# Mirrored pairs of query blocks in three buffers, and an output projection in three rounded passes

## The chip, the cores and the metric

One NeuronCore of one Trainium2 chip runs the whole kernel in one launch. The metric is the device time of a launch in microseconds (us); lower is better. The engines are named as the profile names them: PE is TensorE (matmuls), PEld its weight loads, DVE is VectorE, ACT is ScalarE, POOL is GpSimd, and SP (SyncE) issues the DMAs.

## The reference

The input x has 8 batch elements of 1024 tokens with 256 features. There are 16 heads of 64, a latent of 64 from which keys and values are made, and a branch of three linear layers with a tanh. Everything is float32.

```python
xn = layernorm(x)                                  # over the 256 features, eps 1e-5
q = einsum('bld,dhk->blhk', xn, Wq)                # 16 heads of 64
latent = einsum('bld,dc->blc', xn, Wkv_down)       # 64 numbers per token
k = einsum('blc,chk->blhk', latent, Wk_up)
v = einsum('blc,chk->blhk', latent, Wv_up)
attn = softmax(where(causal, einsum('bqhd,bkhd->bhqk', q, k) / sqrt(64), lowest))
y = einsum('bhqk,bkhd->bqhd', attn, v)
out = x + einsum('bqhd,hdo->bqo', y, Wout) + tanh(xn @ weight @ aux_weight1 @ aux_weight2 + bias)
```

## The kernel before, in words

**Folded weights.** A first part of the program (first_plan) loads and folds weights: Wq with Wk_up (wqk, so that queries meet the latent directly), Wv_up with Wout (wvo), and the three weights of the tanh branch (wff). Where products must be exact enough but cheap, an operand is split into a rounded part (hi, type fp32r) and a residual (lo), and three products hi·hi, hi·lo, lo·hi are summed; three_passes does this (its line is 814). The output projection O is not of this kind: it multiplies plain f32 tiles (line 911).

**Units and steps.** The work of a batch element is 16 units: a block of 128 queries (0 to 7) with an octet of heads (8 of 16). A unit of block i has i + 1 steps, one for each key block, its own block first. 8 elements have 128 units and 576 steps. Before, the units of an octet come in two segments, blocks 3, 7, 4, 0 and then 5, 6, 2, 1 (SEGMENT_BLOCKS).

**What a step and a unit do.** MAX products (line 874) make scores of a head, queries by keys, in one of three PSUM banks; DVE takes row maxima of them (lines 1088, with the causal mask, and 1093). MT turns a unit's maxima, ACT negates them, a DMA places them as one more row of q_lo. ST (lines 843 and 846, two matmuls of 512 columns for four heads) makes scores again, keys by queries, less the maxima, in one of two banks; ACT applies exp into one of seven slots of probs (line 1010). POOL masks the diagonal block and adds up exps (lines 1213, 1225). PV (line 860) multiplies the exps with the latent and accumulates the unit in one bank, in batches of up to four steps that end where a unit ends; ACT copies the sum to y (line 1019). R (line 901) adds the sums of exp over the partitions; a DMA gathers them, DVE takes the reciprocal (RC, line 1104), two DMAs spread it over the partitions of norm, and NM (line 1110) multiplies y by it into norm. O then projects norm with wvo in two halves (O0 and O) of two matmuls, and DVE adds the result to acc; after the second octet acc is stored.

**Queries.** A query item Q makes a pair of heads for the four blocks of a segment: two halves of three products of 512 columns. ACT rounds it to q_hi (line 1064), DVE makes q_lo (line 1196), two DMAs copy q_hi to the other half of the partitions. Two buffers of four blocks are used in turn, so the queries of a segment are made during the segment before it, four items per 18 steps. F makes the tanh branch of a block in six products of 256 columns (line 814 too); T, K, KN turn the normalised x of the next element and make its keys and latents.

**The order.** The order of all engines is one list. The class Order goes through time with tables of durations (PE_TIME, ACT_TIME, DVE_TIME, LANDING), holds when each engine and bank would be free, and places on PE what is ready and due; ST has priority where ACT is idle. Each engine then runs the items of the list that concern it, in that order, and waits on semaphores. ACT, DVE, POOL and SP thus are queues in which an item that waits holds what stands behind it.

```python
elif kind in ("O0", "O"):
    if kind == "O0":
        p1_ready()
        pe.wait_ge(y_normal, key + 1)
    for j in (0, 1) if kind == "O0" else (2, 3):
        last = nc.tensor.matmul(p1_bank[:, 0:D], norm[:, key % Y_SLOTS, j * P:(j + 1) * P],
                                wvo[:, octet_of(key) * PAIRS + j, :], ...)
```

## Time and profile before

| | us |
|---|---|
| runs | 2114.27, 2118.16, 2122.21 (median 2118.16) |
| the profiled execution | 2116.38 |
| its span, first to last instruction | 2114.6 |
| PE busy | 2042.4, 97% |
| DVE busy | 1501.8, 71% |
| POOL busy | 1319.9, 62% |
| ACT busy | 1044.1, 49% |

Busy time is the time in which an engine has at least one instruction under way. Matmuls overlap in the records: the next begins before the last has ended, so a group's mean duration is longer than what one of them takes of the stream; the distance from start to start or from end to end is read from the timeline. The clock column of a stretch is the granted share of TensorE's full clock. The tables of waits tell which engine sat idle until which instruction of another released it.

### The profile page before, as it was taken

What the parts mean: (1) busy time and instruction counts of PE and PEld (TensorE: products, weight loads), DVE (VectorE), ACT (ScalarE), POOL (GpSimd) and SP (SyncE); (2) the same over time, 40 slices, a digit from 0 to 9 for tenths busy, and PEclk for the clock granted to TensorE, in tenths of its full rate; (3) what the DMA queues carried; (4) which work ended last, traced back from release to release, by engine and by line L of the source; (5) the groups of instructions that cost most, each with busy time, mean ns of one, the idle gap of its engine ahead of it and who ended that gap; (6) DMA issues with size and microseconds to landing.
All of it is one profiled execution on the core that took longest, in us unless ns stands there. A gap on an engine that the chain in (4) does not pass through costs nothing.

```text
span 2114.6 us, 32583 instructions
## 1 busy us (share of the span) xinstructions
PE 2042.4 (97%) x9912; PEld 1265.4 (60%) x9912; DVE 1501.8 (71%) x3743; ACT 1044.1 (49%) x1947; POOL 1319.9 (62%) x1163
## 2 busy tenths in 40 slices
PE   6999999999999999999999999999999999999997
PEld 5655666656666566656565656665666556666654
DVE  5868766787677776777676776778757687677662
ACT  4544554545545454544554545455554445545443
POOL 0666666666667565665666666667666566666765
PEclk9999999999999999999999999999999999999999
DMA  3111111211112111111111111111111111111111
GB/s 109 26 36 51 31 45 43 55 37 38 43 36 59 42 36 41 40 48 44 34 49 39 52 34 39 46 42 51 29 49 47 36 50 31 44 52 36 32 31 41
DMA packets 66999, 91.18 MB, mean 43 GB/s; under 512 B 12304, under 2 KB 33680, under 8 KB 66832
## 3 DMA queue, kind: packets, MB, share of 16 engines
q1 hardware_dynamic: 66832, 89.11, 15.3%
q8 instruction: 86, 1.41, 0.3%
q14 instruction: 81, 0.66, 0.1%
HBM read 45.55 MB, written 8.91 MB: 26 GB/s over the span
## 4 chain that ended last, share of the span: by engine, by line
PE 72%; DVE 16%; issue 4%; DMA 2%; ACT 2%; SPq 1%; POOL 0%; POOLq 0%; DVEq 0%
PE ps L860 20%; PE ps L874 12%; PE ps L843 10%; PE ps L911 10%; PE ps L846 9%; PE ps L814 8%; DVE maxima L1093 3%; PE ps L901 3%; DVE ps L1088 2%; DVE norm L1110 2%; DVE xn L1172 2%; DVE rows L1104 1%; DVE q_lo L1196 1%; DMA rows<-norm 1%; ACT q_hi L1064 1%
## 5 line engine op out<-in xcount | busy, mean ns | idle before, releaser
L1225 POOL TENSOR_TENSOR p_sum<-p_sum,probs 128x512 f32<-128x512 f32 x672 | 867.6, 1316 | 326.3 <-ACT probs L1010 325.5
L1010 ACT ACTIVATE probs<-ps 128x512 f32<-128x512 f32 x1152 | 673.2, 597 | 494.3 <-PE ps L846 467.1
L1088 DVE CUSTOM_DVE_ANT_0 ps<-ps,causal 128x256 f32<-128x256 f32 (+3 forms) x1024 | 495.5, 502 | 215.3 <-PE ps L874 206.5
L860 PE MATMUL ps<-probs,latent 128*64 128x512 f32 x2304 | 541.1, 601 | 0.0
L843 PE MATMUL ps<-q_hi,k_hilo 128*128 128x512 f32 x1152 | 499.4, 434 | 9.3 <-ACT probs L1010 9.1
L874 PE MATMUL ps<-k_hilo,q_hi 128*128 128x512 f32 (+3 forms) x1536 | 481.4, 368 | 19.1 <-DVE maxima L1088 11.0
L1093 DVE TENSOR_REDUCE maxima<-ps 128x1 f32<-128x512 f32 x512 | 351.4, 686 | 158.9 <-PE ps L874 156.7
L846 PE MATMUL ps<-q_lo,k_ones 65*128 65x512 f32 x1152 | 456.0, 396 | 0.0
L874 PEld LDWEIGHTS ps<-k_hilo,q_hi 128*128 128x128 f32 x1536 | 277.6, 189 | 176.2 <-issue 55.4
L1225 POOL TENSOR_TENSOR p_sum<-probs 128x512 f32<-128x512 f32 x224 | 292.2, 1321 | 131.5 <-ACT probs L1010 130.6
L1213 POOL TENSOR_SCALAR_AFFINE_SELECT probs<-probs 128x512 f32<-128x512 f32 x256 | 162.9, 639 | 316.3 <-ACT probs L1010 314.8
L860 PEld LDWEIGHTS ps<-probs,latent 128*64 128x64 f32 x2304 | 153.7, 136 | 277.2 <-issue 240.0
L911 PE MATMUL ps<-wvo,norm 128*128 128x256 f32 x1024 | 267.3, 388 | 15.7 <-DVE norm L1110 15.0
L843 PEld LDWEIGHTS ps<-q_hi,k_hilo 128*128 128x128 f32 x1152 | 217.2, 189 | 82.1 <-ACT probs L1010 47.1
L846 PEld LDWEIGHTS ps<-q_lo,k_ones 65*128 65x128 f32 x1152 | 217.5, 189 | 27.1
L911 PEld LDWEIGHTS ps<-wvo,norm 128*128 128x128 f32 x1024 | 188.0, 191 | 65.4 <-issue 28.9
L1196 DVE TENSOR_TENSOR q_lo<-ps,q_hi 64x512 fp32r<-64x512 f32 x256 | 175.6, 686 | 33.8 <-ACT q_hi L1064 31.5
L1031 ACT ACTIVATE norm<-ps 128x256 f32<-128x256 f32 x128 | 49.2, 385 | 258.1 <-PE ps L901 258.1
L1064 ACT ACTIVATE q_hi<-ps 64x512 fp32r<-64x512 f32 x256 | 151.7, 593 | 47.8 <-PE ps L814 42.1
L1019 ACT ACTIVATE y<-ps 128x512 f32<-128x512 f32 x128 | 76.6, 598 | 179.5 <-PE ps L860 179.3
L1110 DVE TENSOR_TENSOR norm<-y,norm 128x512 f32<-128x512 f32 x128 | 130.4, 1019 | 33.6 <-DMA norm<-recips 33.0
L1104 DVE RECIPROCAL rows<-rows 8x128 f32<-8x128 f32 x128 | 120.7, 943 | 40.2 <-DMA rows<-norm 36.8
(93 smaller groups left out, 1488.5 us busy)
## 6 DMA issues: line engine op xcount, KB each, us to landing
q_hi<-q_hi SPq DMA_DIRECT2D x256, 128.0 KB, 2.3
norm<-recips SPq DMA_DIRECT2D x256, 128.0 KB, 2.9
x_in<-in_L_attn_x_bld SPq DMA_DIRECT2D x8, 1024.0 KB, 5.5
out_x<-acc SPq DMA_DIRECT2D x64, 128.0 KB, 1.7
q_lo<-rows SPq DMA_DIRECT2D x128, 4.0 KB
rows<-norm SPq DMA_DIRECT2D x128, 4.0 KB
recips<-rows SPq DMA_DIRECT2D x128, 4.0 KB
probs<-in_L_attn_Wq SPq DMA_DIRECT2D x1, 1024.0 KB, 8.0
```

Source lines behind the costliest of these rows:

```text
L843: nc.tensor.matmul(bank, k_hilo[par][:, blk], q_hi[seg][:, g:OCTET:2, columns(unit)], start=True, stop=False)
L846: nc.tensor.matmul(bank, k_ones[par][:, blk], q_lo[seg][:, g:OCTET:2, columns(unit)], start=False, stop=True).then_inc(st_full, 1)
L860: last = nc.tensor.matmul(y_bank[g * LATENT:(g + 1) * LATENT, :], latent[par][:, key_block(unit, s), :], probs[:, t % PT_SLOTS, g * BANK:( ...
L874: nc.tensor.matmul(max_bank[n_max % MAX_BANKS][:, 0:w], q_hi[seg % 2][:, h, columns(unit)], k_hilo[par][:, k0:k0 + w], start=True, stop=Tr ...
L911: last = nc.tensor.matmul(p1_bank[:, 0:D], norm[:, key % Y_SLOTS, j * P:(j + 1) * P], wvo[:, octet_of(key) * PAIRS + j, :], start=(j == 0) ...
L1010: nc.scalar.activation(probs[:, t % PT_SLOTS, g * BANK:(g + 1) * BANK], st_bank[(2 * t + g) % ST_BANKS], ACT.Exp).then_inc(exp_done, 1)
L1064: nc.scalar.activation(q_hi[seg % 2][rows, 2 * j + g, :], p0_bank[rows, :], ACT.Copy).then_inc(p0_hi, 1)
L1088: nc.vector.tensor_tensor_reduce(bank, bank, causal[:, BANK - w:BANK], 1.0, LOWEST, ALU.add, ALU.max, maxima[:, unit % 4, h, 0:1]).then_in ...
L1093: nc.vector.tensor_reduce(maxima[:, unit % 4, h, 1:2], bank, AX.X, ALU.max).then_inc(max_free, 1)
L1110: nc.vector.tensor_tensor(norm[:, slot, :], y[:, slot, :], norm[:, slot, :], ALU.mult).then_inc(y_normal, 1)
L1196: last = nc.vector.tensor_tensor(q_lo[seg % 2][0:LATENT, 2 * j + g, :], p0_bank[rows, :], q_hi[seg % 2][rows, 2 * j + g, :].bitcast(F32), ...
L1225: nc.gpsimd.tensor_tensor(sums, other, probs[:, slot, part], ALU.add).then_inc(pool_done, 1)
```

## The change

**Order.** The eight blocks are paired with their mirror images: (3, 4), (2, 5), (1, 6), (0, 7). A pair with one octet is a half of 9 steps; the halves of a pair with octet 0 and octet 1 follow one another. q_hi and q_lo hold two blocks of an octet in each of three buffers instead of four blocks in each of two, and the queries of a half are made two halves ahead. A query item now makes four heads for two blocks: each of its halves is six products of 256 columns, and its two copies move the same bytes in pieces of 1 KB instead of 2 KB per partition.

**Output projection.** NM writes into y. A new item HI (ACT) rounds y to split_hi, a new item LO (DVE) subtracts to split_lo, and O is twelve products in two halves by three_passes, with wvo_hi and wvo_lo. There are two slots of the split; HI waits for the O of two units before. The residual wvo_lo is made in the first part by four subtractions on DVE.

**Banks.** Each kind of product has banks by name (HOMES), the same eight as before, and the semaphores that free a bank are separate ones. R's copy waits for the NM of three units before instead of its O.

**Times of the order.** O, NM, FA, LN4 get other durations, HI and LO get entries, LEAD goes from 12 to 11 steps (maxima ahead of scores), the margin of 300 ns before a PV batch is placed instead of waiting goes to 0, and the margin for an idle ACT from 300 to 100 ns.

The core of the diff:

```diff
-SEGMENT_BLOCKS = [[3, 7, 4, 0], [5, 6, 2, 1]]
-PLACE = {0: 0, 3: 1, 4: 2, 7: 3, 1: 0, 2: 1, 5: 2, 6: 3}
+HALF_BLOCKS = [(3, 4), (2, 5), (1, 6), (0, 7)]
...
-ST_BANKS, PT_SLOTS, Y_SLOTS, SUM_SLOTS = 2, 7, 3, 2
+PT_SLOTS, Y_SLOTS, SPLIT_SLOTS, SUM_SLOTS, Q_BUFS = 7, 3, 2, 2, 3
+HOMES = {"ST": (0, 1), "MAX": (2, 3, 4), "Y": (5,), "P0": (6,), "P1": (7,)}
...
-PE_TIME = {"ST": (462, 665), "PV": (846, 1070), "R": (462, 680), "MT": (60, 330), "O0": (864, 1100),
-           "O": (864, 1100), "F": (708, 920), "T": (440, 660), "K0": (693, 900), "K": (693, 900),
+PE_TIME = {"ST": (462, 665), "PV": (846, 1070), "R": (462, 680), "MT": (60, 330), "O0": (693, 900),
+           "O": (693, 900), "F": (708, 920), "T": (440, 660), "K0": (693, 900), "K": (693, 900),
            "KN": (900, 1100), "Q0": (693, 900), "Q": (693, 900)}
...
-            "FT": (420, 470), "T": (510, 650), "K": (1180, 1300),
+            "FT": (420, 470), "HI": (510, 650), "T": (510, 650), "K": (1180, 1300),
...
-            "F": (390, 520), "FA": (700, 950), "RC": (970, 1050), "NM": (750, 900),
-            "LN0": (800, 900), "LN1": (3000, 3200), "LN4": (700, 1300)}
+            "F": (390, 520), "FA": (850, 950), "RC": (970, 1050), "NM": (1140, 1200), "LO": (1140, 1200),
+            "LN0": (800, 900), "LN1": (3000, 3200), "LN4": (1300, 1500)}
...
-LEAD = 12
+LEAD = 11
...
-        self.f = [(b * STEPS + s * SEG_STEPS + 3 * k + 1, (b, i)) for b in range(batches)
-                  for s in range(2) for k, i in enumerate(SEGMENT_BLOCKS[s])]
-        self.x_at = [(b * STEPS + 2 * SEG_STEPS - 4, b + 1) for b in range(batches - 1)]
+        self.f = [(b * STEPS + 3.5 * n + 1, (b, HALF_BLOCKS[n // 2][n % 2])) for b in range(batches)
+                  for n in range(BLOCKS)]
+        self.x_at = [(b * STEPS + STEPS // 2 - 6, b + 1) for b in range(batches - 1)]
...
+            if half < HALVES - 2 or b + 1 < self.batches:
+                out += [(t + 0.2 + 1.5 * j, "Q", (ahead, j)) for j in range(2)]
...
-        return max(at, self.p1_free) if u < Y_SLOTS or u - Y_SLOTS in self.out else 1e12
+        return max(at, self.earliest("P1")) if u < Y_SLOTS or u - Y_SLOTS in self.normal else 1e12
...
-            if not found or min(found, key=lambda c: c[0])[0] > max(now, self.sum_ready()) + 300:
+            if not found or min(found, key=lambda c: c[0])[0] > max(now, self.sum_ready()):
...
-            idle_act = self.free["ACT"] < now + 300
+            idle_act = self.free["ACT"] < now + 100
...
-        q_hi = [sb(f"q_hi{i}", [P, OCTET, HALF], F32R) for i in range(2)]
-        q_lo = [sb(f"q_lo{i}", [LATENT + 1, OCTET, HALF], F32R) for i in range(2)]
+        q_hi = [sb(f"q_hi{i}", [P, OCTET, 2 * P], F32R) for i in range(Q_BUFS)]
+        q_lo = [sb(f"q_lo{i}", [LATENT + 1, OCTET, 2 * P], F32R) for i in range(Q_BUFS)]
...
+        split_hi = sb("split_hi", [P, SPLIT_SLOTS, BANK], F32R)
+        split_lo = sb("split_lo", [P, SPLIT_SLOTS, BANK], F32R)
...
-        wvo = sb("wvo", [P, HEADS // 2, D])
+        wvo_hi = sb("wvo_hi", [P, HEADS // 2, D], F32R)
+        wvo_lo = sb("wvo_lo", [P, HEADS // 2, D], F32R)
...
+            elif what == "fold wvo":
+                for n, bank in enumerate((5, 7, 6)):
+                    dve.wait_ge(w_copied, 14 + n)
+                    nc.vector.tensor_tensor(wvo_part(wvo_lo, n), ps[:, bank, :],
+                                            wvo_part(wvo_hi, n).bitcast(F32),
+                                            ALU.subtract).then_inc(w_split, 1)
...
                 elif kind in ("O0", "O"):
 
                     if kind == "O0":
-                        p1_ready()
-                        pe.wait_ge(y_normal, key + 1)
-                    for j in (0, 1) if kind == "O0" else (2, 3):
-                        last = nc.tensor.matmul(p1_bank[:, 0:D], norm[:, key % Y_SLOTS, j * P:(j + 1) * P],
-                                                wvo[:, octet_of(key) * PAIRS + j, :],
-                                                start=(j == 0), stop=(j == PAIRS - 1))
+                        p1_bank = take_bank("O", key)
+                        pe.wait_ge(norm_lo, key + 1)
+                    p1_bank = ps[:, bank_of["O", key], :]
+                    slot, first = key % SPLIT_SLOTS, octet_of(key) * PAIRS
+                    last = three_passes(
+                        p1_bank[:, 0:D],
+                        lambda a, j: (split_hi, split_lo)[a][:, slot, j * P:(j + 1) * P],
+                        lambda b, j: (wvo_hi, wvo_lo)[b][:, first + j, :],
+                        chunks=(0, 1) if kind == "O0" else (2, 3), of=PAIRS)
                     if kind == "O":
                         last.then_inc(p1_full, 1)
...
-                    seg, j = key
-                    at = (seg % SEGMENTS // 2 * PAIRS + j) * P
-                    last = three_passes(p0_bank, lambda a, c: (wqk_hi, wqk_lo)[a][:, c, at:at + P],
-                                        lambda b, c: x_blocks((xT_hi, xT_lo)[b], c, seg),
-                                        chunks=[0 if kind == "Q0" else 1])
+                        take_bank("Q", key)
+                    half, jj = key
+                    p0_bank = ps[:, bank_of["Q", key], :]
+                    part = 0 if kind == "Q0" else 1
+                    at = (octet_of(2 * half) * PAIRS + 2 * jj + part) * P
+                    last = three_passes(p0_bank[:, part * 2 * P:(part + 1) * 2 * P],
+                                        lambda a, c: (wqk_hi, wqk_lo)[a][:, c, at:at + P],
+                                        lambda b, c: x_blocks((xT_hi, xT_lo)[b], c, half))
...
-                        act.wait_ge(y_normal, unit - Y_SLOTS + 1)
-                    nc.scalar.activation(y[:, unit % Y_SLOTS, :], y_bank, ACT.Copy).then_inc(y_copied, 1)
+                        act.wait_ge(norm_lo, unit - Y_SLOTS + 1)
+                    nc.scalar.activation(y[:, unit % Y_SLOTS, :], ps[:, bank_of["Y", unit], :],
+                                         ACT.Copy).then_inc(y_copied, 1)
...
                     if key >= Y_SLOTS:
-                        act.wait_ge(p1_full, count.p1("O", key - Y_SLOTS) + 1)
...
+                        act.wait_ge(y_normal, key - Y_SLOTS + 1)
...
+                elif kind == "HI":
+                    act.wait_ge(y_normal, key + 1)
+                    if key >= SPLIT_SLOTS:
+                        act.wait_ge(p1_full, count.p1("O", key - SPLIT_SLOTS) + 1)
+                    nc.scalar.activation(split_hi[:, key % SPLIT_SLOTS, :], y[:, key % Y_SLOTS, :],
+                                         ACT.Copy).then_inc(norm_hi, 1)
...
-                    nc.vector.tensor_tensor(norm[:, slot, :], y[:, slot, :], norm[:, slot, :],
+                    nc.vector.tensor_tensor(y[:, slot, :], y[:, slot, :], norm[:, slot, :],
                                             ALU.mult).then_inc(y_normal, 1)
+                elif kind == "LO":
+                    slot = key % SPLIT_SLOTS
+                    dve.wait_ge(norm_hi, key + 1)
+                    nc.vector.tensor_tensor(split_lo[:, slot, :], y[:, key % Y_SLOTS, :],
+                                            split_hi[:, slot, :].bitcast(F32),
+                                            ALU.subtract).then_inc(norm_lo, 1)
...
+                    even, odd = slice(4 * jj, 4 * jj + 4, 2), slice(4 * jj + 1, 4 * jj + 4, 2)
+                    buf = q_hi[half % Q_BUFS]
+                    sp.dma_start(buf[low, even, :].bitcast(F32),
+                                 buf[top, even, :].bitcast(F32)).then_inc(q_twice[half % Q_BUFS][jj], 16)
+                    sp.dma_start(buf[top, odd, :].bitcast(F32),
+                                 buf[low, odd, :].bitcast(F32)).then_inc(q_twice[half % Q_BUFS][jj], 16)
```

## Rows read from the trace of the kernel before

**Rows 1.** the page, part 1: engine, busy us (share of the span), instructions

```profile
PE 2042.4 (97%) x9912; PEld 1265.4 (60%) x9912; DVE 1501.8 (71%) x3743; ACT 1044.1 (49%) x1947; POOL 1319.9 (62%) x1163
```

**Rows 2.** the page, part 4: the chain that ended last, share of the span

```profile
PE 72%; DVE 16%; issue 4%; DMA 2%; ACT 2%; SPq 1%; POOL 0%; POOLq 0%; DVEq 0%
```

**Rows 3.** stretches: us, busy of PE, PEld, DVE, ACT, POOL, clock, DMA, GB/s

```profile
300.00:560.00 260.00, 254.37 (x1240) 157.12 (x1236) 188.49 (x471) 130.58 (x245) 166.91 (x146) 1.00 0.15 42
...
2080.00:2114.60 34.60, 24.03 (x102) 13.35 (x97) 7.95 (x11) 8.46 (x16) 12.50 (x12) 0.85 0.13 39
```

**Rows 4.** waits of PE: us in total, times, longest

```profile
PE ps L911 <- DVE norm L1110: 15.0, 19, 4.2
PE ps L874 <- DVE maxima L1088: 11.0, 19, 0.9
PE ps L843 <- ACT probs L1010: 9.1, 26, 0.6
PE ps L814 <- DVE q_lo L1196: 7.0, 7, 1.0
```

**Rows 5.** waits of all engines: the weight loads' rows

```profile
PEld ps L874 <- DVE maxima L1088: 46.6, 100, 1.4
PEld ps L874 <- DVE maxima L1093: 22.4, 41, 1.0
PEld ps L843 <- ACT probs L1010: 47.1, 158, 1.1
```

**Rows 6.** timeline of PE (start us, us, what): a half of O between scores

```profile
614.48 0.39 PE L846 MATMUL ps<-q_lo,k_ones 65*128 65x512 f32 x1
614.72 1.03 PE L911 MATMUL ps<-wvo,norm 128*128 128x256 f32 x4
615.39 0.59 PE L843 MATMUL ps<-q_hi,k_hilo 128*128 128x512 f32 x1
```

**Rows 7.** timeline of PE: three query products of 512 columns, and the next product

```profile
606.75 0.39 PE L814 MATMUL ps<-xT_hi,wqk_hi 128*128 128x512 f32 x1
...
607.44 0.28 PE L874 MATMUL ps<-k_hilo,q_hi 128*128 128x256 f32 x1
```

**Rows 8.** timeline of PE: six products of F, and the next score product

```profile
601.77 0.28 PE L814 MATMUL ps<-wff_hi,xT_hi 128*128 128x256 f32 x1
...
602.49 0.44 PE L843 MATMUL ps<-q_hi,k_hilo 128*128 128x512 f32 x1
```

**Rows 9.** timeline of all engines: a weight load in F

```profile
601.77 0.19 PEld L814 LDWEIGHTS ps<-wff_lo,xT_hi 128*128 128x128 f32 x1
```

**Rows 10.** groups on ACT (count, busy us, mean ns, idle before): copy of y

```profile
L1019 ACT ACTIVATE y<-ps 128x512 f32<-128x512 f32 x128 | 76.6, 598 | 179.5 <-PE ps L860 179.3
```

**Rows 11.** groups on DVE: a MAX reduction, NM, the normalisation of x

```profile
L1093 DVE TENSOR_REDUCE maxima<-ps 128x1 f32<-128x512 f32 x512 | 351.4, 686 | 158.9 <-PE ps L874 156.7
L1110 DVE TENSOR_TENSOR norm<-y,norm 128x512 f32<-128x512 f32 x128 | 130.4, 1019 | 33.6 <-DMA norm<-recips 33.0
L1172 DVE TENSOR_SCALAR xn<-x_in,mean_var,ln 128x256 f32<-128x256 f32 x64 | 57.1, 935 | 0.6 <-PE ps L930 0.3
```

**Rows 12.** timeline of the end: NM alone, and two O at the end

```profile
2099.18 0.69 DVE L1110 TENSOR_TENSOR norm<-y,norm 128x512 f32<-128x512 f32 x1
...
2100.01 3.75 PE L911 MATMUL ps<-wvo,norm 128*128 128x256 f32 x8 [4.25 <-DVE norm L1110]
...
2104.28 3.78 PE L911 MATMUL ps<-wvo,norm 128*128 128x256 f32 x8 [0.51 <-DVE acc L1119]
```

**Rows 13.** timeline of PE: a PV batch and the product behind it

```profile
627.29 1.19 PE L860 MATMUL ps<-probs,latent 128*64 128x512 f32 x4
628.40 0.50 PE L874 MATMUL ps<-k_hilo,q_hi 128*128 128x512 f32 x1
```

**Rows 14.** DMA issues (count, KB each, us to landing): the query copies

```profile
q_hi<-q_hi SPq DMA_DIRECT2D x256, 128.0 KB, 2.3
```

**Rows 15.** groups on POOL: the sums of exp

```profile
L1225 POOL TENSOR_TENSOR p_sum<-p_sum,probs 128x512 f32<-128x512 f32 x672 | 867.6, 1316 | 326.3 <-ACT probs L1010 325.5
```

More of the change, by code:

```diff
@@ L163, in after, with earliest, takes, leaves @@
         self.later.sort(key=lambda item: item[0])
+    def earliest(self, home):
+        return min(self.bank_free[b] for b in HOMES[home])
+    def takes(self, home, kind, key):
+        bank = min(HOMES[home], key=lambda b: self.bank_free[b])
+        self.bank[kind, key] = bank
+        self.bank_free[bank] = 1e12
+    def leaves(self, kind, key, when):
+        self.bank_free[self.bank[kind, key]] = when
     def flush(self):
@@ L169, in flush @@
             if kind in ("QL", "TL", "KL"):
-                self.p0_free = self.run("DVE", when, DVE_TIME[kind])
-                if kind == "TL":
-                    self.turned_x[key] = self.p0_free
+                self.leaves(kind[0], key, self.run("DVE", when, DVE_TIME[kind]))
+                self.split[kind, key] = self.free["DVE"]
             elif kind == "FT":
@@ L197, in flush @@
             elif kind == "NM":
+                self.multiplied[key] = self.run("DVE", when, DVE_TIME[kind])
+                if key < SPLIT_SLOTS or key - SPLIT_SLOTS in self.out:
+                    self.after(self.multiplied[key], "HI", key)
+            elif kind == "HI":
+                self.after(self.run("ACT", when, ACT_TIME[kind]), "LO", key)
+            elif kind == "LO":
                 self.normal[key] = self.run("DVE", when, DVE_TIME[kind])
@@ L274, in place_max @@
         self.plan.append(("MAX", self.maxima[self.n_max]))
+        self.takes("MAX", "MAX", self.maxima[self.n_max])
         slot = max(0.42 * w + 16, 112)
@@ L281, in place_max @@
         self.max_free.append(self.run("DVE", end, (dve, dve + (180 if whole else 130))))
+        self.leaves("MAX", self.maxima[self.n_max], self.max_free[-1])
         self.n_max += 1
@@ L308, in place_f @@
         self.n_f += 1
-        self.p1_free = self.run("DVE", self.on_pe("F", ready), DVE_TIME["F"])
-        self.after(self.p1_free, "FT", key)
+        self.takes("P1", "F", key)
+        end = self.run("DVE", self.on_pe("F", ready), DVE_TIME["F"])
+        self.leaves("F", key, end)
+        self.after(end, "FT", key)
     def place_r(self, ready):
@@ L315, in place_r @@
         self.plan.append(("R", u))
-        self.p1_free = self.run("ACT", self.on_pe("R", ready), ACT_TIME["R"])
-        self.after(self.p1_free, "RG", u)
+        self.takes("P1", "R", u)
+        end = self.run("ACT", self.on_pe("R", ready), ACT_TIME["R"])
+        self.leaves("R", u, end)
+        self.after(end, "RG", u)
     def place_p0(self, ready):
@@ L439, in body_plan @@
 def body_plan(batches):
-    return Order(batches).build()
+    order = Order(batches)
+    plan = order.build()
+    return plan, order.bank
 def first_plan():
@@ L485, in of, with residual @@
         return self.at[kind, kind, key]
+    def residual(self, kind, key):
+        return self.at["split", kind, key]
     def p0(self, kind, key):
@@ L1273, in sync_program @@
                                  ).then_inc(x_loaded, 16)
-            for j in range(PAIRS):
-                sp.wait_ge(q_twice[j], 32 * sum(k == "Q" and key[1] == j for k, key in plan))
+            for i in range(Q_BUFS):
+                for j in range(2):
+                    uses = sum(k == "Q" and key[0] % Q_BUFS == i and key[1] == j for k, key in plan)
+                    if uses:
+                        sp.wait_ge(q_twice[i][j], 32 * uses)
             turned = sum(k == "MT" for k, _ in plan)
@@ L1280, in sync_program, with run @@
             if outputs:
-                for s in range(2):
-                    sp.wait_ge(stored[s], 16 * outputs // 2)
-        def run(plan, p0_banks, load=None, make_constants=None):
+                for s in range(BLOCKS // 2):
+                    sp.wait_ge(stored[s], 16 * outputs // (BLOCKS // 2))
+        def run(plan, bank_of, load=None, make_constants=None):
             with nc.Block() as block:
```

393 lines of the change are left out of this document (221 added, 172 removed).

## Prediction

> **What bounds the kernel now.** I read the page from the top. TensorE (PE) is busy 97% of the span, VectorE (DVE) 71%, GpSimd (POOL) 62%, ScalarE (ACT) 49% [rows 1]; the chain that ended last lies 72% on PE, 16% on DVE, 2% on ACT [rows 2]. Then the stages: a steady stretch of 260 us has PE busy for 254.37 us at full granted clock, and only the last 35 us are at 0.85 [rows 3]. So the time is the sum of what PE streams plus the gaps in that stream, and the question for every edit is whether it shortens the stream, or makes PE wait. PE's busy share hides small gaps, because matmuls overlap in the records. I therefore take costs from the spacing of starts or ends in the timeline, and gaps from the tables of waits. Behind DVE the PE itself idles 15.0 us (output projection O waits for the normalised rows), 11.0 us (maximum products MAX wait for a bank) and 7.0 us (queries Q wait for their residual); behind ACT 9.1 us (scores ST wait for exp) [rows 4]. Its weight loads, which run ahead of the matmuls and partly lie under them, wait 46.6 and 22.4 us for the maxima and 47.1 for exp [rows 5].
>
> **Output projection: cheaper on PE.** Before, a unit needs two halves of two f32 products 128x256, which the trace records as four matmuls per half. A score product ends at 614.48 + 0.39 = 614.87, four records of O follow, and the next score product ends at 615.39 + 0.59 = 615.98 [rows 6]. Between them lie 1.11 us, of which 0.233 belong to that score product (three of 512 columns take 0.69 us [rows 7], so one 0.23), so a half takes 0.87 us of stream and a unit 1.74. After, a half is six rounded (fp32r) products of 256 columns. The trace has exactly this shape, six in a row with a weight load each: the tanh branch F starts at 601.77 and the next score product at 602.49, so six take 0.72, one 0.12 [rows 8]. A unit then takes 1.44. Saved: 0.30 us in each of 128 units = **-38 us**, all of it on the path.
>
> **Queries: a little dearer.** Six products of 512 columns become twelve of 256 for the same columns. Three of 512 span 606.75 to 607.44 = 0.69 [rows 7], so an item costs 1.38; twelve of 256 cost 1.44 by [rows 8]. That is +0.03 to +0.06 in 128 items; I take 0.03, since the rounded 256 spacing of 0.12 is the upper side of 0.11 to 0.13 in the six: **+4 us** (0 to +8).
>
> **Weight loads double beside that.** Here lies the one thing that could undo both numbers. A weight load is recorded with 0.19 us [rows 9], longer than the 0.12 spacing of [rows 8], so in F the loads lie under the running products: the spacing decides. The Trainium skill, "TensorE: Matmul & The Clock Gate", section "Part 3: Packing small matmuls — row/col tiling", says that a weight load overlaps products in flight only when it goes to another row group; here all use the full array, and the rule would put load and product behind one another. By this rule O would get dearer and not cheaper; the trace disagrees, with 0.12 per load and product. I keep it as a rival, priced from rows below.
>
> **New work on ACT and DVE.** Each unit gets HI (an ACT copy of 128x512, nearest row 598 ns [rows 10]) and LO (a DVE subtraction of two SBUF tiles of 128x512; nearest row the normalisation NM, 1019 ns mean [rows 11], 0.69 when alone at the end [rows 12]). That is 128 x 0.60 = 77 us for ACT (1044 to 1121) and 128 x 1.02 = 130 us for DVE (1502 to 1632, about 78% of the new span). They are no stream of PE; they cost what PE waits for. How much of DVE's work reaches PE today: 15.0 + 11.0 + 7.0 = 33 us of 1501.8, 2.2%; with the weight loads' waits, 69 us more, 6.8% [rows 1, 4, 5]. ACT: 9.1 to 56.2 of 1044.1, 0.9% to 5.4%. At these shares the new work costs 2.9 to 8.9 + 0.7 to 4.2 = 3.6 to 13 us; **+7 us**, near the lower half, because the loads' waits lie partly under products. The waits themselves: HI waits on ACT for NM and for the O of two units before, and behind it in ACT's queue stand exps and copies of y, for which ST and PV wait; LO waits on DVE for HI, and behind it stand MAX reductions, whose three banks cover about 3 x 0.69 us (a reduction's mean [rows 11]). O waits for LO instead of NM: 1.6 us later per unit, which stays off the path as long as PE has scores and maxima to place; its cover is that O is picked only when due.
>
> **The order of units and the third query buffer.** Units now come in mirrored pairs of nine steps, and queries are made two pairs ahead instead of one segment ahead. The products (ST, PV, MAX, sums R, turns MT) are the same in number and shape. Batches of PV end at unit ends as before, with the same unit lengths, so I keep their count; a batch more costs the change of tile, 0.2 us on leaving (a PV batch ends at 628.48, the next product at 628.90, where 0.23 is its own [rows 13]) and, I estimate, as much on entering, so 16 batches more or fewer are 6 us either way. The planned DVE times come nearer to the trace: NM 750 to 1140 against 1019, the normalisation of x 700 to 1300 per two instructions against 2 x 935 [rows 11]. The plan missed 0.27 x 128 + 1.17 x 32 = 72 us of DVE work, and at the shares above that is 2 to 5 us of gaps. With queries made earlier, part of the 7.0 us behind the residual goes too. I take **-7 us** (0 to -33, all that PE idles behind DVE). What is late next where a MAX no longer waits is the exp behind ST, as the table of waits has it.
>
> **SyncE's queue.** The two DMAs of a query item move the same 128 KB in pieces half as long; they land in 2.3 us now [rows 14] and are wanted some five steps later than they are issued, so 0. HI and LO issue no DMA. The gather of the sums is moved ahead of O (R waits for NM, no longer for O of three units before), and the MT row, the reciprocals and the stores keep their mutual order on SP: 0.
>
> **Start and end.** Two of the first four query items move from the start into the steady part: 0 in sum. Four DVE residuals of the folded output weight, 0.69 each, of which the last stands behind the last ACT copy: **+1 us**. At the end, the O of three units stand in a row now, the first two 3.75 and 3.78 us long at the lowered clock [rows 3, 12]. In the new order the last unit has eight steps, and the two O before it fall under those: -7.5. Against this POOL sets the pace of those steps, 2 x 1.32 us each [rows 15], where PE needs about 1.8 (two ST of 0.47, one PV of 0.86), 0.8 x 7 = +6, and HI and LO add 1.3. Together **0** (-8 to +7).
>
> **Sum.** The profiled execution took 2116.4 us, of it 2114.6 in the span; the median of the three runs is 2118.2, 1.8 above, and I make no difference of that. 2116.4 - 38 + 4 + 7 - 7 + 1 + 0 = **2083 us**.
>
> **Rivals.**
> (B) The gaps go. If better figures and earlier queries took away all 33 us of PE's idle time behind DVE and LO added none to speak of: 2050. For it: the plan's errors. Against: DVE gets 130 us more to do.
> (C) The gap takes the gain: no change, about 2116. ACT is the sensitive queue: exp frees the two ST banks. If each HI held PE for 0.27 us (less than half of its own length), 128 x 0.27 = 34 us are gone. Against: exps today reach PE at 5.4% at most.
> (D) Slower: DVE becomes late at MAX. The place: LO stands in DVE's queue waiting for HI, which waits in ACT's queue; LO and that wait are 1.02 + 0.6 = 1.6 us per unit, 207 us in all. From 22% of it on PE (45 us) the kernel is slower by more than 0.5%; at 35%, 72 us, it takes 2116.4 - 34 + 72 = 2155. For it: DVE at 78% on average is fuller in bursts, where maxima, residuals and layer norm meet, and the loads' waits for maxima are the largest behind DVE. Against: 6.8% at most today, at 71%.
> (E) The change doesn't make products cheaper because weight loads set the spacing, 0.19 each [rows 9]: O 12 x 0.19 = 2.28 against 1.74, Q 2.28 against 1.38: 128 x (0.54 + 0.90) = +184, 2300 us. The section of the Trainium skill named above would have it so; [rows 8] speak against it.
>
> **Chances.** Forecast 0.66, B 0.08, C 0.14, D 0.09, E 0.03. About 0.5%, 10.6 us, is what a measurement of this kernel can tell from no change. Faster: forecast and B, 0.74; the same: C, 0.14; slower: D and E, 0.12. The range takes in B at the low end (2050) and the upper bounds of the unknown terms (+4 for Q, +7 for HI and LO, +7 for the end, +7 where the better figures bring nothing, +6 for batches: 2114) and most of C: 2050 to 2122. Left out are D, E and the ends.
>
> **What would show it.** Right: O's halves as six matmuls 0.12 apart; Q as six of 256 per half at the same spacing; DVE busy near 1630 and ACT near 1120; PE's waits behind DVE near today's 33 us, those of the weight loads for the maxima near 69. Wrong: O's spacing over 0.15 (E); long waits of PE or of its loads for maxima, with DVE idle behind the split copy (D); more waits of ST for exp, with ACT idle behind NM (C); a span where PE is busy 97% again but with more batches of PV.

## The result, and the profile after

The changed kernel takes **2111.48 us** (median of 20 runs, 2107.52 to 2118.26) against 2120.26 for the kernel before (20 runs on the same chips, 2114.27 to 2129.27): ratio 0.9958, interval 0.9948 to 0.9969. It is faster, by 0.4%; the forecast was 2083, a gain of 33 us, and 9 came. The profiled execution took 2112.04 us, 2110.3 of it in the span.

The page of the changed kernel: the totals of part 1, the row of the granted clock in part 2, and the head of the chain of waits in part 4.

```profile
PE 2023.1 (96%) x11192; PEld 1327.0 (63%) x11192; DVE 1609.9 (76%) x3875; ACT 1102.5 (52%) x2075; POOL 1346.3 (64%) x1163
...
PEclk8999999999999999999999999999999999999999
...
PE 84%; DVE 11%; issue 1%; ACT 1%; DMA 0%; SPq 0%; ACTq 0%
```

DVE has 108 us more than in [rows 1] and ACT 58, mostly for the new steps LO and HI. Another 22 us of DVE were forecast (1632) and not needed: NM and LO are a little shorter than NM was [rows 11]. The groups of the new work, by line, with busy time, mean and the idle time before them:

```profile
L1216 DVE TENSOR_TENSOR split_lo<-y,split_hi 128x512 fp32r<-128x512 f32 x128 | 117.6, 919 | 24.3 <-ACT split_hi L1130 23.9
L1211 DVE TENSOR_TENSOR y<-y,norm 128x512 f32<-128x512 f32 x128 | 113.1, 884 | 38.8 <-DMA norm<-recips 38.3
L1130 ACT ACTIVATE split_hi<-y 128x512 fp32r<-128x512 f32 x128 | 80.0, 625 | 13.8 <-DVE y L1211 12.4 <-ACT latent L1153 1.2
```

The projection is what was forecast. A stretch of PE's timeline (start, length, product) where both halves of a unit stand together, between two score products:

```profile
315.86 0.33 PE L891 MATMUL ps<-wvo_hi,split_hi 128*128 128x256 f32 x1
316.03 0.28 PE L891 MATMUL ps<-wvo_lo,split_hi 128*128 128x256 f32 x1
...
317.21 0.28 PE L891 MATMUL ps<-wvo_hi,split_lo 128*128 128x256 f32 x1
317.33 0.40 PE L937 MATMUL ps<-q_hi,k_hilo 128*128 128x512 f32 x1
```

Twelve products from 315.86 to 317.33, 0.12 each, 1.47 in all. So the gain was made and something took it. The waits of PE (what for, us in total, times, longest), to be set beside [rows 4]:

```profile
PE ps L967 <- DVE maxima L1194: 25.3, 7, 3.6
PE ps L891 <- DVE split_lo L1216: 11.5, 4, 10.3
PE ps L1022 <- DVE xn L1281: 10.6, 8, 1.4
PE ps L982 <- DVE joined L1200: 10.3, 8, 1.5
PE ps L937 <- ACT probs L1101: 2.7, 13, 0.3
```

The waits for q_lo are gone, ST's for exp fell from 9.1 to 2.7, O's for its rows is one long wait at the very end and little else. The weight loads' waits for maxima, 69 us in [rows 5] and forecast to stay, are down to 0.3. New is the first line: **seven waits of 3.6 us**, one in each batch element but the last. Together the first four lines, all behind DVE, are 57.7 us. The timelines of DVE, POOL and PE show one of the seven:

```profile
435.64 0.64 DVE L1255 BATCH_NORM_AGGREGATE mean_var<-stats 128x2 f32<-128x6 f32 x8
436.31 0.57 DVE L1258 TENSOR_SCALAR ln<-mean_var 128x8 f32<-128x8 f32 x1
436.91 1.20 DVE L1260 TENSOR_SCALAR bits<-ln 128x8 int32<-128x8 int32 x1
...
441.81 1.19 DVE L1270 SCALAR_TENSOR_TENSOR ln<-ln,bits 128x8 f32<-128x8 f32 x1
443.04 0.17 DVE L1266 TENSOR_TENSOR ln<-ln 128x8 f32<-128x8 f32 x1
...
444.24 0.69 DVE L1194 TENSOR_REDUCE maxima<-ps 128x1 f32<-128x512 f32 x1
434.31 8.67 POOL L1335 TENSOR_TENSOR p_sum<-p_sum,probs 128x512 f32<-128x512 f32 x7 [1.17 <-ACT probs L1101]
445.08 0.55 PE L967 MATMUL ps<-k_hilo,q_hi 128*128 128x256 f32 x1 [3.62 <-DVE maxima L1194]
446.96 0.37 PE L982 MATMUL ps<-ident,joined 128*8 128x128 f32 x1 [1.32 <-DVE joined L1200]
```

This is the layer norm of the next batch element, the item LN1 of the order: eight mean_var and twelve operations on 128x8 values, each needing the one before. Behind it, four items LN4 normalise two blocks of x each. In the new order the chain of LN1 falls at step 33 of the element, beside seven sums of POOL back to back (8.67 us, 1.24 apart). While these run, each small operation but the first takes 1.2 us; as soon as POOL is done, at 442.98, the same operations take 0.17. The chain lasts 8.6 us (435.64 to 444.24); the plan books 3.0. Maximum reductions stand behind it in DVE's queue, their three banks fill, and PE stands for 3.62 and then 1.32 us. Nor is that all, as the windows show (start and end; busy time and instructions of PE, PEld, DVE, ACT, POOL; then the granted clock, DMA share, GB/s):

```profile
445.00:451.80 6.80, 5.39 (x20) 4.80 (x21) 5.72 (x18) 1.77 (x4) 0.64 (x1) 0.50 0.11 41
451.80:560.00 108.20, 106.46 (x604) 70.95 (x604) 84.01 (x193) 60.14 (x114) 66.26 (x59) 1.00 0.15 41
```

After the idle time the granted clock is at half, 1.2 GHz in place of 2.4, for 6.8 us; it happens seven times, once behind each chain, first at 189.0. A query item falls into it, and its products are 0.21 apart, where the timeline of O above has 0.12:

```profile
448.61 0.41 PE L891 MATMUL ps<-xT_hi,wqk_hi 128*128 128x256 f32 x1
448.82 0.42 PE L891 MATMUL ps<-xT_lo,wqk_hi 128*128 128x256 f32 x1
```

In the kernel before, the clock is full from 26.2 to 2098.1 us. There the chain of LN1 fell at step 35, beside two masks of POOL (timeline of DVE, then POOL, of the kernel before):

```profile
435.80 0.17 DVE L1151 TENSOR_SCALAR bits<-ln 128x8 int32<-128x8 int32 x1
...
436.81 0.49 DVE L1157 TENSOR_TENSOR ln<-ln 128x8 f32<-128x8 f32 x1
...
438.78 0.69 DVE L1093 TENSOR_REDUCE maxima<-ps 128x1 f32<-128x512 f32 x1
436.63 0.65 POOL L1213 TENSOR_SCALAR_AFFINE_SELECT probs<-probs 128x512 f32<-128x512 f32 x1 [1.75 <-ACT probs L1010]
```

It ran from 434.93 to 438.75, 3.8 us, and only the operations met by a mask took longer than 0.17.

A ledger from the ends of the 1152 exp instructions on ACT (144 per element), in us. It puts the missing time in its places:

| | before | after | difference |
|---|---|---|---|
| first exp of the steady part ends | 55.1 | 60.0 | +4.9 |
| end of element 0 | 308.4 | 319.9 | +11.5 |
| one element, mean of elements 1 to 6 | 257.76 | 255.98 | -1.78 |
| element 7 (no LN1 in it) | 238.0 | 229.9 | -8.1 |
| from the last exp to the end of the span | 21.7 | 24.7 | +3.0 |

The element without a chain gains 8.1 us, those with one 1.8. Element 0 has a chain too, and two query items more than before; from the first exp to its last it takes 259.9 us, against 253.3.

### The profile page after: what moved, and what is told of

Same layout as the page of the kernel before. It is cut to its first block, busy times and chain, and to the rows that moved or that the text cites. A ratio compares the mean times of both kernels' runs of the same rounds, so it can differ in the third digit from the quotient of the medians.

```text
span 2110.3 us, 35427 instructions
## 1 busy us (share of the span) xinstructions
PE 2023.1 (96%) x11192; PEld 1327.0 (63%) x11192; DVE 1609.9 (76%) x3875; ACT 1102.5 (52%) x2075; POOL 1346.3 (64%) x1163
## 4 chain that ended last, share of the span: by engine, by line
PE 84%; DVE 11%; issue 1%; ACT 1%; DMA 0%; SPq 0%; ACTq 0%
PE ps L953 22%; PE ps L891 21%; PE ps L967 13%; PE ps L937 12%; PE ps L940 11%; PE ps L993 3%; DVE ps L1189 2%; DVE xn L1281 1%; DVE maxima L1194 1%; DVE stats L1251 1%; PE ps L982 1%; DVE rows L1205 1%; PE ps L1022 1%; DVE split_lo L1216 1%; DVE ln L1267 1%
## 5 line engine op out<-in xcount | busy, mean ns | idle before, releaser
L1335 POOL TENSOR_TENSOR p_sum<-p_sum,probs 128x512 f32<-128x512 f32 x672 | 882.3, 1341 | 192.6 <-ACT probs L1101 192.3
L1189 DVE CUSTOM_DVE_ANT_0 ps<-ps,causal 128x512 f32<-128x512 f32 (+3 forms) x1024 | 496.6, 502 | 239.8 <-PE ps L967 232.8
L937 PE MATMUL ps<-q_hi,k_hilo 128*128 128x512 f32 x1152 | 478.0, 415 | 4.7 <-ACT probs L1101 2.7
L1323 POOL TENSOR_SCALAR_AFFINE_SELECT probs<-probs 128x512 f32<-128x512 f32 x256 | 179.0, 701 | 420.6 <-ACT probs L1101 414.3
L891 PE MATMUL ps<-wvo_hi,split_hi 128*128 128x256 f32 x512 | 150.0, 293 | 13.1 <-DVE split_lo L1216 11.5
L891 PE MATMUL ps<-xT_hi,wqk_hi 128*128 128x256 f32 x512 | 154.0, 301 | 0.0
L891 PE MATMUL ps<-xT_lo,wqk_hi 128*128 128x256 f32 x512 | 149.2, 291 | 0.0
L891 PE MATMUL ps<-xT_hi,wqk_lo 128*128 128x256 f32 x512 | 149.0, 291 | 0.0
```

The source lines that it names most:

```text
L891: last = nc.tensor.matmul(dst, weights(a, c), moving(b, c), start=(c == 0 and n == 0), stop=(c == of - 1 and n == 2))
L937: nc.tensor.matmul(bank, k_hilo[par][:, blk], q_hi[buf][:, g:OCTET:2, columns(unit)], start=True, stop=False)
L1189: nc.vector.tensor_tensor_reduce(bank, bank, causal[:, BANK - w:BANK], 1.0, LOWEST, ALU.add, ALU.max, maxima[:, unit % 4, h, 0:1]).then_in ...
L1323: nc.gpsimd.affine_select(out=v, in_=v, pattern=[[0, 4], [1, P]], compare_op=ALU.is_ge, fill=0.0, base=0, channel_multiplier=-1).then_inc( ...
L1335: nc.gpsimd.tensor_tensor(sums, other, probs[:, slot, part], ALU.add).then_inc(pool_done, 1)
```

## The experiments

All times are medians; each ratio is to the kernel before, run on the same chip in the same batch. Two theories stood at first: the misplaced chain takes the gain (A), or the new order, the new DVE work or the start does (B).

**1. The chain moved.** In the finished list of the order LN1 goes behind the score products of step 38, the first two LN4 behind those of 40 and 41.

```diff
-    return plan, order.bank
+    return later(plan), order.bank
```

> The changed kernel with one thing moved: in the finished list the layer norm's chain of small DVE operations (LN1) and its two first normalisations stand behind the scores of steps 38, 40 and 41 of an element instead of step 33; nothing else differs. Theory A (the chain runs beside a train of seven sums on POOL, each small operation then lasts as long as one of those, 1.2 us instead of 0.17; PE idles 3.6 and 1.3 us behind it and afterwards works 6.8 us at half clock, which costs 3.4): 7 times about 8 us come back, 2112 - 58 = about 2054, between 2048 and 2070; the chain is shorter than 5 us, and the granted clock is 1.00 between 300 and 1860 us. Theory B (the added DVE and ACT work of the split eats the gain, wherever the chain stands): 2108 to 2116, the clock still falls once per element or PE idles elsewhere by as much.

2094.43 us, ratio 0.9875 (0.986 to 0.989): 17 us better than the change, between the two forecasts (2048 to 2070 and 2108 to 2116). Its timeline of DVE and its waits of PE:

```profile
454.29 0.17 DVE L1280 TENSOR_TENSOR ln<-ln 128x8 f32<-128x8 f32 x1
454.49 1.13 DVE L1281 SCALAR_TENSOR_TENSOR ln<-ln 128x8 f32<-128x8 f32 x1
```

```profile
PE ps L981 <- DVE maxima L1208: 20.4, 7, 2.9
```

POOL starts its next sums at 454.32, and from there the operations are long again. The chain takes 5.0 us, and PE still waits 2.9 per element.

**2. The kernel before with its chain moved.** LN1 goes behind step 43, the first two LN4 behind 45 and 46.

> The kernel before with the same chain moved the other way: from step 35, where POOL has two masks and a gap, to behind step 43, within the eight steps of block 7 where POOL adds sums. Theory A: the chain lasts 7 to 9 us instead of 4.3, PE idles 3 to 4 us more in each of seven elements, and where the clock falls 3.4 more are lost: 2118 + 20 to 58, that is 2138 to 2178. Theory B (the chain's place does not matter): 2110 to 2128.

2141.09, ratio 1.0102 (1.0084 to 1.012). The time is the one of theory A, the mechanism is not: the chain takes 4.0 us there and not 7 to 9, and only one of its twelve operations takes over 0.9 us. PE's new waits stand behind the normalisations of LN4, which came to lie in a row beside six sums of POOL. The waits of PE, and the timeline of DVE:

```profile
PE ps L888 <- DVE maxima L1107: 19.2, 7, 2.8
```

```profile
474.25 4.70 DVE L1186 TENSOR_SCALAR xn<-x_in,mean_var,ln 128x256 f32<-128x256 f32 x4
478.99 0.69 DVE L1107 TENSOR_REDUCE maxima<-ps 128x1 f32<-128x512 f32 x1
```

So the place of DVE work that stands in one piece costs 20 us in the old order too, but of the chain LN1 itself this run shows nothing.

**3. Four items of queries at the start,** as in the kernel before, instead of two.

> The changed kernel with four query items at the start, as the kernel before has it (two halves' queries before the first maxima, the two items removed from the steady part). The start took 4.9 us longer after the change (first exp at 60.0 instead of 55.1 us). If PE's wait for the first query copies and the half clock that follows made that: first exp at 56 to 57 us after 1.4 us x 2 of queries moved there, and the time falls by 2 to 5 us plus the two items, to 2105 to 2109. If the residuals of the output weight made it: first exp at 61 to 63, time 2112 or above.

2108.87, ratio 0.994 (0.9927 to 0.9953), 2.6 us better than the change. The time is the first forecast's, but the first exp ends at 61.1, as in the second, so the wait for the query copies is not what makes the start late.

**4. Order and queries alone.** The change with O as plain f32 products, without HI, LO and the split weights. (The projection alone in the old order was not run.)

> The changed kernel with the output projection as before: plain f32 products, no rounding copy on ACT and no residual on DVE; order, query buffers and planned times as changed. PE has 38 us more to stream, DVE 118 and ACT 80 less. Theory A (what the change loses is the chain's place, a property of the order): the loss stays and the projection's gain is missing: 2112 + 38 - 4 to 10 = 2140 to 2150, and PE's clock falls once per element here too. Theory B (the split's work on DVE and ACT ate the gain): only little slower or even faster than the change, 2085 to 2120.

2156.74, ratio 1.0167 (1.0153 to 1.0181), above both forecasts (2140 to 2150 by theory A). The new order costs some 35 us by itself, and the rounded projection brings 45 in it. The order's list is made anew here, without HI and LO, so it is not the changed kernel's item by item.

**5. The chain taken apart.** Its operations stand one by one behind the score products of steps 34 to 39; the first two LN4 stand as in run 1.

```diff
+            at, new = 2 * (step - 34) + item[1][3], b + 1
+                if 0 <= at < 11:
+                    out.append(("LP", (new, at)))
+                elif at == 11:
+                    out.append(("LN1", new))
```

> The changed kernel with the layer norm chain LN1 taken apart: its twelve steps stand one by one behind the score products of steps 34 to 39, between the maximum reductions, instead of in one piece; LN4 (0) and (1) behind steps 40 and 41 as in the run with the chain moved. Theory A (the undivided chain on DVE holds back the maxima, PE idles 2.9 us per batch element even after the move and then runs at half clock for 3.4 us): 2094 - 7 x 2.9 - 7 x 3.4 / 2 = 2062, say 2055 to 2075, no wait of MAX for maxima above 1 us, granted clock 1.0 from 70 to 2080 us. Theory B (what is left after the move is not the chain): 2088 to 2098.

**2081.23**, ratio 0.9812 (0.9796 to 0.9829): 30 us of the change's missing gain are back, though not the 49 of theory A. An element now takes 251.70 us. The waits of PE:

```profile
PE ps L987 <- DVE maxima L1232: 11.6, 9, 1.6
PE ps L1042 <- DVE xn L1306: 10.1, 8, 1.3
```

**6. Order alone, chain taken apart.**

> The new order and query buffers with the projection in plain f32 (2157 before), and the chain LN1 taken apart in the same way. Theory A (the new order costs time because of the chain alone): the 35 us above the kernel before go, but for 1 to 4 us of the queries: 2115 to 2128. Theory B (the order costs by other things too, batches, queries, or waits of O): over 2135, with waits of PE for norm or acc left in the table.

2141.38, ratio 1.0098 (1.0076 to 1.012): theory B. So the chain is 15 of the 35 us; the order alone stays about 20 us dearer, 3 us per element (260.74). O is not where they are: from the end of one matmul to the end of the next, summed over O's products of elements 1 to 6, it takes 30.82 us per element, 30.38 in the kernel before. By the same sum the first ST product takes 38.74 against 36.51, and PV 66.88 against 65.82, in 222 batches against 208. Why is left open.

**7. The kernel before, chain taken apart,** at steps 36 to 41.

> The kernel before with its chain LN1 taken apart in the same way (steps 36 to 41, LN4 behind 42 and 43). Theory A (there the chain held nothing back): no change, 2112 to 2128. Theory B (a chain in one piece costs PE time in any order): 2085 to 2108.

2130.14, ratio 1.005 (1.0033 to 1.0067): neither theory; it is slower. The pieces now meet POOL's sums. Of its 84 small operations 28 take over 0.9 us, where in the kernel before none does. One of them:

```profile
440.90 1.21 DVE L1113 TENSOR_TENSOR ln<-bits 128x8 f32<-128x8 f32 x1
```

**8. POOL's sums in halves,** two instructions of 128x256 in place of one of 128x512; the DVE program is untouched.

```diff
-                nc.gpsimd.tensor_tensor(sums, other, probs[:, slot, part],
-                                        ALU.add).then_inc(pool_done, 1)
+                for half in (slice(0, BANK // 2), slice(BANK // 2, BANK)):
+                    last = nc.gpsimd.tensor_tensor(sums[:, half], other[:, half],
+                                                   probs[:, slot, part][:, half], ALU.add)
+                last.then_inc(pool_done, 1)
```

> The changed kernel, each POOL sum of 128x512 done as two of 128x256, one after the other; nothing else differs. Theory A (a small DVE operation beside POOL's sums waits out one POOL instruction): the operations of LN1 take 0.6 to 0.7 us instead of 1.2, the chain 5.5 to 7.5 us instead of 8.6, and the time is 2090 to 2108. Theory B (they are slowed by POOL's work as such, or by something else): 1.2 us each as before, 2108 to 2118.

2106.02, ratio 0.9928 (0.9909 to 0.9947). DVE's timeline:

```profile
435.95 0.66 DVE L1260 TENSOR_SCALAR bits<-ln 128x8 int32<-128x8 int32 x1
...
442.81 0.65 DVE L1270 SCALAR_TENSOR_TENSOR ln<-ln 128x8 f32<-128x8 f32 x1
```

The time is within theory A's range. Each of the small operations takes 0.65 now: one POOL instruction each. The length of the chain was forecast too short: POOL's fourteen halves last 9.67 us, through all of the chain, eleven operations wait, and it takes 8.4 us. That the small operations wait out one POOL instruction is shown; that shortening these shortens the chain much is not.

**9 and 10. The chain in four groups** behind steps 37 to 39, where POOL is mostly idle, and the same with four items of queries.

> As the run with the chain taken apart, but the twelve steps stand in four groups of two to four behind the score products of steps 37 to 39, where POOL makes masks and few sums; LN4 as there. Theory A (what was left, 11.6 us of PE waiting for maxima and half clock four times 3.4 us, comes from single steps that still wait out a POOL sum of 1.26 us): 2081 - 10 - 7 = 2064, say 2058 to 2074, hardly an operation of the chain over 0.9 us. Theory B (the rest has another cause): 2077 to 2086. Theory C (three or four steps together hold the maxima again): over 2086.

> The same, and four items of queries at the start, as in the kernel before. Theory A: 2 to 3 us less than the run without them, as from the changed kernel: 2061. Theory B: the same as that run.

2096.16 (0.989, 0.987 to 0.991) and 2091.86 (0.9864, 0.9842 to 0.9886): theory C. The 84 small operations are shorter in sum than in run 5 (34 us against 46), yet PE waits more. The longest waits stand behind the last group, three in a row of which two still meet POOL's sums (1.22 and 1.20 us at 461.03 in run 9), and the reductions stand behind all three:

```profile
PE ps L986 <- DVE maxima L1231: 20.1, 15, 2.6
```

**11. LO done twice,** on top of run 5, to price DVE work by itself.

> The run with the chain taken apart (2081), with the subtraction LO done twice in each of the 128 units, the second behind the first: 128 x 0.92 = 118 us more on DVE, nothing on PE or ACT. The prediction's share (2.2% to 6.8% of DVE's work reaches PE): 2084 to 2089. Rival D (from 22%): 2107 or more, with O waiting for split_lo or MAX for maxima.

2212.66, ratio 1.0442 (1.0419 to 1.0465). DVE's busy time rises from 1608.1 to 1757.0, 149 us, and the time by **131 us**, 88% of it; the prediction's shares said 2.2% to 6.8%. Its waits of PE:

```profile
PE ps L912 <- DVE split_lo L1264: 54.0, 41, 10.7
PE ps L988 <- DVE maxima L1233: 45.2, 37, 2.4
```

From here on the question was whether PE feels all DVE work like that, or only what the plan does not know of (theory S).

**12. LO twice, and booked.** The same instructions in an order planned for them.

```diff
-"LO": (1140, 1200),
+"LO": (2280, 2340),
```

> LO done twice as before (2213), but now the plan books it: its DVE time for LO is 2280 ns instead of 1140. The same instructions, another order. Theory S (what DVE does beyond what the plan booked for it reaches PE nearly in full; booked work costs little): well below, 2095 to 2150. Theory T (a DVE that is 79% busy holds PE back however the work is ordered): 2190 to 2230.

2147.45, ratio 1.0137 (1.0119 to 1.0156): theory S, 66 us over run 5, half of the 131. Booking brings half of the cost back, and not all; O's waits for split_lo fell from 54.0 to 16.1, those for maxima from 45.2 to 18.2.

**13. The changed kernel, chain in one piece, booked as 8.0 us** instead of 3.0.

```diff
-"LN1": (3000, 3200)
+"LN1": (8000, 8200)
```

> The changed kernel (2111), the layer norm chain LN1 in one piece as it is, but booked with 8.0 us instead of 3.0. Theory S: a good part of the 30 us that taking the chain apart gave back comes back here too: 2080 to 2098. Theory T (a chain in one piece stops the maxima, booked or not, since three banks cover 2 us of 8): 2105 to 2120.

**2088.44**, ratio 0.9859 (0.9841 to 0.9877): theory S, 23 of run 5's 30 us, by one figure of the plan. Its timeline of DVE and PE, its waits of PE, and its window from 62 to 2075 us (columns as above):

```profile
432.44 0.64 DVE L1255 BATCH_NORM_AGGREGATE mean_var<-stats 128x2 f32<-128x6 f32 x8
...
438.64 1.22 DVE L1270 SCALAR_TENSOR_TENSOR ln<-ln,bits 128x8 f32<-128x8 f32 x1
...
441.92 0.69 DVE L1194 TENSOR_REDUCE maxima<-ps 128x1 f32<-128x512 f32 x1
444.43 0.35 PE L967 MATMUL ps<-k_hilo,q_hi 128*128 128x256 f32 x1 [0.77 <-DVE maxima L1189]
```

```profile
PE ps L967 <- DVE maxima L1189: 13.3, 22, 0.9
```

```profile
62.00:2075.00 2013.00, 1976.71 (x10944) 1272.95 (x10943) 1591.79 (x3785) 1080.42 (x2040) 1347.03 (x1151) 1.00 0.15 43
```

The chain meets the same train of POOL and is longer still, 9.5 us (432.44 to 441.92). But the plan now puts scores, queries, PV and the sums R where it used to put maxima, PE waits 0.77 us, and the granted clock is full all through the window (the change has 0.99 there, and its row of forty slices on the page shows nothing of it, for a slice is 53 us long). The figure changes the whole list behind the chain, so that all 23 us are the chain's is argued; shown is that the long waits and the half clock are gone.

**14. The kernel before with NM done twice,** which its plan does not know.

> The kernel before with the multiplication NM done twice per unit, the second on the first's result, so the rows are multiplied by the reciprocals twice over: 128 x 1.02 = 130 us more on DVE that the plan doesn't know. The prediction's share (2.2% to 6.8% of DVE's work reaches PE): 2121 to 2127. Theory S (unbooked work reaches PE nearly in full in the old order too): 2200 to 2250.

2230.92, ratio 1.0534 (1.051 to 1.0557). DVE goes from 1501.8 to 1642.0, +140 us; the time +113, 81%. Theory S holds for the old order too. Waits of PE:

```profile
PE ps L912 <- DVE norm L1114: 78.1, 59, 5.2
PE ps L875 <- DVE maxima L1089: 28.8, 29, 2.2
```

**15. The chain taken apart and four items of queries.**

> The chain taken apart (2081) and four items of queries at the start. Theory A: as after the change, 2 to 3 us less, 2078. Theory B: up to 8 us less, 2073, if the start stays at full clock as it did in the run with the chain in groups.

**2075.31** (2070.63 to 2079.36), ratio 0.9797 (0.9773 to 0.9822): between the two forecasts, the fastest, ahead of both kernels. The totals of its page:

```profile
PE 2008.1 (97%) x11192; PEld 1311.7 (63%) x11192; DVE 1604.3 (78%) x3875; ACT 1103.2 (53%) x2075; POOL 1343.3 (65%) x1163
```

## Why the prediction was wrong

**The step that failed** is "The order of units and the third query buffer", -7 us with a range of 0 to -33. It priced batches, better DVE figures and earlier queries, all of them gains or nothing, and did not look at where the new order puts the one long serial piece of DVE work, the layer norm chain. Its new place costs 30 us by run 5 and 23 by run 13. The cost is not the chain's length (run 13 has a longer one) but that the plan books 3.0 us for 8.6 and lines maxima up behind it. The batches that the step did price are not the loss: PV runs in 194 batches instead of 208.

**The method behind the +7 for HI and LO** failed too, though its result did no harm. An average share of DVE's work that reaches PE (2.2% to 6.8%) was taken as the price of more of it. Runs 11 and 14 measure 88% and 81% for work that the plan does not know, run 12 46% for work that it does (66 of 145 us, in an order made anew). NM and LO came with booked times of 1140 ns each, above the 884 and 919 that they take, and so were on the cheap side. What HI and LO cost in the change itself was not measured. A sensitivity is measured by adding work, not read from the waits that a tuned order has left.

**O, -38:** right, in its mechanism and nearly in its size. Over elements 1 to 6 the time from the end of one matmul to the end of the next, summed over O's products, falls from 30.38 to 24.15 us per element, 8 x 6.2 = 50. Of these sums 1.45 and 0.28 us are times in which PE stood idle before O, which the prediction holds in another term (the waits behind DVE); without them 40 us remain. A unit had cost 1.90 with those waits, where the prediction took 1.74 from an undisturbed half, and costs 1.51.

**Q, +4:** the same sum over Q's products goes from 23.94 to 24.37 per element, 8 x 0.43 = 3.4, but that it fits is luck. The first figure holds 0.99 us of waits, and in the second some 12 products per element run 0.21 apart, at half clock, 1.1 us that are the chain's. Without both, the stream goes from 22.95 to about 23.3, 8 x 0.34 = 2.7: dearer, as forecast, and inside the range. In run 5 the sum is 23.29.

**Start, +1, and end, 0:** +4.9 and +3.0. At the end O stands 10.3 us for the last split_lo, where three O of the old order covered part of such a wait. At the start the clock is at half for 20.4 us in the profiled run, against 3.4 before. Four query items took 2.6, 4.3 and 5.9 us off in three pairs of runs, each about as much as such runs scatter, all the same way; why the start runs at half clock is left open.

**Summed up:** the chain 30, start 4 and end 3 over their terms, O 12 under its own (its waits counted in), make 25 of the 29 us between 2083 and the profiled 2112. The other 4 are not assigned. Element 0 is not in this sum: it takes 3.9 us more than the elements behind it (259.9 against 255.98), where it took 4.5 less before. The two query items moved into it are about 3 of that; the prediction took them as 0, for a start that would be shorter by as much, and it is longer.

**Luck in the number.** Without the chain the change would have come close to its forecast: run 5 takes 2081, the forecast was 2083. Two misses cancel there. Order and queries with the chain apart cost some 20 us (run 6), where -7 and +4 stood, and from run 6 to run 5 the projection brings 60, where -38 and +7 stood. Of these 60, O's products are 52 (30.82 to 24.36 per element); PV batches, 222 in run 6 and 194 in run 5, would be about 10 by the prediction's price, an estimate.

**The rivals.** B did not come: PE waits more behind DVE than before, not less. C's time, about 2116, nearly came, but not by its mechanism: ST waits less for exp than before. D named the place, reductions late behind DVE where layer norm meets them, but put it down to LO. E fell: by [rows 9] a load takes 0.19 us, and twelve loads with their products took 1.47. The sentence of the Trainium skill ("TensorE: Matmul & The Clock Gate", section "Part 3: Packing small matmuls — row/col tiling") from which E came does not agree with these rows. The same section also says that a load is pulled ahead of products in flight when it targets the background weight buffer, which would allow what the rows show; which of the two happened here, no row tells.

## What to carry to other kernels

When an order changes, find every long serial chain in it and look at what now runs beside it and behind it; the edit's own operations are the easier part. A plan pays for the difference between what it books and what really happens at that place: here one corrected figure was worth 23 us. To know what a busy engine's work costs, do it twice and time it: here the share of waits said 2% to 7%, and added work cost 46% to 88% of its time. And look at what stands in front of a wait before naming its cause: in run 2 the time came as forecast, from other work than the work named.

## What the runs showed of the hardware

The chain's operations on DVE, whose operands lie in SBUF, wait for POOL's running instruction: 0.17 us alone, 1.2 beside sums that follow each other at 1.24, 0.65 beside sums half as wide (run 8). Normalisations of x wait as well, 0.4 alone and up to 1.38 in the row of run 2. The 512 maximum reductions that read PSUM take 0.69 at most, the 301 that meet a sum included, while NM and LO, with two operands in SBUF, range from 0.68 to 1.85. The Trainium skill has this in "SBUF — State Buffer", section "Who interferes with whom": a DVE instruction with two inputs in SBUF contends with a GpSimd instruction that reads SBUF, for a pair of ports that is held exclusively, by whichever issues first. The trace agrees with it. The operation of L1260 above, which has one tensor as input, waits as well, 1.20 us, and the section names tensor_scalar among those that can contend. The rule would have been worth weighing in the prediction, for by it the price of the chain is a matter of its neighbours.

Idle times of PE of 3.62 us (the change) were followed by 6.8 us at half the granted clock in all seven elements, those of 2.9 us (run 1) by 3.4 or 6.8 us in all seven, and those of 1.6 us (run 5) by 3.4 us in four of seven. After the longest one of run 13, 1.3 us, the clock stayed full, and so it did after one of 1.6 us in the kernel before. At 6.8 us a fall costs PE up to 3.4 us of its stream, an estimate by half of that time, nearly as much as the idle time that brought it.
